# The mask ahead of the forward rows' copy, and the spectrum's copy a step later

**Profile.** The page is one execution under the profiler, slowest core; times in us unless marked ns, Lnnn a source line. Parts: engine busy times, 40 slices in busy tenths (PEclk is TensorE's granted clock), DMA queues, the critical chain, the costliest instruction groups (busy, mean ns, idle before and its releaser), DMA issues. The chain is left out here.

```text
span 3480.7 us, 65814 instructions
## 1 busy us (share of the span) xinstructions
PE 3095.8 (89%) x24560; PEld 1948.2 (56%) x24560; DVE 2698.2 (78%) x4431; ACT 1639.5 (47%) x2872; POOL 2340.2 (67%) x1288
## 2 busy tenths in 40 slices
PE   3899999999999999999998666778658999999997
PEld 2455555555555555555554566666545555556553
DVE  1899989999999999999998565778656567665661
ACT  6445445455454554653442220777315554535551
POOL 1789989999899898998998000445224556656564
PEclk9899999999999999999999888899779999999998
DMA  6456455465554654644443888653944667767658
GB/s 143 96 128 149 121 137 138 122 157 125 138 139 114 151 131 122 156 122 109 124 114 85 256 253 141 197 166 126 160 106 128 154 168 184 172 174 187 170 131 201
DMA packets 627564, 513.04 MB, mean 147 GB/s; under 512 B 111616, under 2 KB 523072, under 8 KB 626496
## 3 DMA queue, kind: packets, MB, share of 16 engines
q1 hardware_dynamic: 579120, 472.47, 55.7%
q10 hardware_dynamic: 48144, 36.57, 3.5%
HBM read 258.27 MB, written 71.30 MB: 95 GB/s over the span
## 5 line engine op out<-in xcount | busy, mean ns | idle before, releaser
L272 POOL TENSOR_TENSOR c_pr<-c_pr 128x1024 f32<-128x1024 f32 x384 | 950.5, 2475 | 95.6 <-DVE c_pr L589 68.0
L489 PE MATMUL c_p<-c_y,w_hi 64*64 64x512 f32 x1024 | 530.5, 620 | 58.6 <-DVE c_pr L589 30.4
L589 DVE SCALAR_TENSOR_TENSOR c_pr<-c_p,b3p,c_x0o 128x512 f32<-128x512 f32 x640 | 474.5, 742 | 79.6 <-PE c_p L492 56.6
L492 PE MATMUL c_p<-c_ys,w_hi 64*64 64x512 f32 x1024 | 531.0, 620 | 0.0
L491 PE MATMUL c_p<-c_ys,w_hi 64*64 64x512 f32 x1024 | 530.9, 620 | 0.0
L490 PE MATMUL c_p<-c_y,w_hi 64*64 64x512 f32 x1024 | 530.9, 620 | 0.0
L598 DVE SCALAR_TENSOR_TENSOR c_py<-c_x0o,c_w,c_py 128x512 f32<-128x512 f32 x640 | 475.8, 743 | 15.7 <-ACT c_py L402 14.9
L1799 PE MATMUL s_pc<-s_gw,s_b 128*128 128x512 f32 x960 | 431.8, 601 | 10.4 <-DMA s_gw<-s_g 8.1
L1296 POOL TENSOR_TENSOR r_out<-r_x,r_out 128x1024 f32<-128x1024 f32 x64 | 153.8, 2403 | 406.1 <-DVE r_out L1365 402.9
L464 PE MATMUL c_pf<-c_th,wf_hi 128*128 128x512 f32 x768 | 356.9, 465 | 7.0 <-DVE c_out L609 6.1
L464 PE MATMUL c_p<-c_xh,w_hi 128*128 128x512 f32 x768 | 337.0, 439 | 9.1 <-POOL c_xl L298 6.5
(11 more groups left out here) (225 smaller groups left out, 7251.8 us busy)
## 6 DMA issues: line engine op xcount, KB each, us to landing
s_gw<-s_g SPq DMA_DIRECT2D x160, 272.0 KB, 5.4
c_x<-in_x_rows_dram SPq DMA_DIRECT2D x256, 160.0 KB, 3.5
c_x0o<-c_x0e SPq DMA_DIRECT2D x256, 130.0 KB, 3.6
c_xc<-in_x_dram SPq DMA_DIRECT2D x128, 256.0 KB, 4.5
c_ys<-c_y SPq DMA_DIRECT2D x256, 128.0 KB, 3.0
c_to<-c_te SPq DMA_DIRECT2D x256, 128.0 KB, 2.5
c_xr<-in_x_dram SPq DMA_DIRECT2D x256, 128.0 KB, 2.9
x<-c_out SPq DMA_DIRECT2D x256, 128.0 KB, 2.4
```

Of the source, the lines that this page charges most:

```text
L272: pool.tensor_tensor(PR[:, 2 * k:2 * k + 2, :], PR[:, 2 * k - 2:2 * k, :], PR[:, 2 * k:2 * k + 2, :], ALU.add).then_inc(add_done, 1)
L489: pe.matmul(a[LO, :], w3[LO, k, LO], Y[LO, m.s, :], **both)
L492: pe.matmul(b[LO, :], w3[UP, k + 1, UP], YS[UP, m.s, :], **both).then_inc(w3_done, 2)
L589: dve.scalar_tensor_tensor(rows(PR[:, k, :] if k < 8 else PL[:, m.s, :]), rows(p3[(9 * m.n + k) % 4][:, :]), t.b3p[:, bass.ds(m.b, 1), k], ...
```

**Timings so far.**

| what | us |
|---|---|
| median of 3 runs (lowest, highest) | 3478.32 (3474.79, 3486.45) |
| the profiled execution: its own time, its span | 3482.48, 3480.7 |
| 2184 to 2500 us: PE / DVE / ACT / POOL busy of 316 | 241.94 / 239.24 / 227.66 / 153.80 |
| DVE in it: L1365 product x64, mean of one | 78.2, 1.221 |
| DVE in it: L1356 mask x64, mean of one | 77.7, 1.215 |
| DVE in it: L1360 ZL x63, mean of one | 43.5, 0.690 |
| DVE in it: L1351 copy of the forward rows x64, mean of one | 43.6, about 0.68 |
| POOL: L1296 subtraction x64, mean of one | 153.8, 2.403 |

**Reference program.**

```python
x_ht = dht_2d(x)                                   # x = _gn(x), 8 x 64 x 128 x 128
out_ht = spectral_pass(x_ht, weights1, size1, size2)
x_reconstructed = idht_2d(out_ht)
mask = (jnp.abs(x - x_reconstructed) > ERR_TH).astype(x.dtype)
x_refine = x * mask
x_refine_ht = dht_2d(x_refine)
out_ht = out_ht + spectral_pass(x_refine_ht, refine_weights1, size1, size2)
return idht_2d(out_ht)
```

**Change tried.** On VectorE, the mask now stands ahead of the forward rows' copy within a step. The copy of a sample's finished spectrum (`pH` to `HM`) no longer stands at the end of the step in which the last columns are made, but in step 1 of the sample after, behind the forward rows' copy; the last sample's follows the loop. The clearing of `HD` moves from step 0 to step 1 of the closing pass. VectorE's loop over the samples is written out, where the other engines keep theirs. `straight_steps` itself only moves within the file.

```diff
+def straight_steps(body):
+    for b in range(B + 1):
+        body(b, b % 2, b < B, b > 0)
...
                 for q in range(NT):
-                    if q == 0 and not here:
-                        dve.memset(HD[:, :, :, :], 0.0).then_inc(cleared, 1)
-                    if here and q == NT // 2 and not (isinstance(b, int) and b == B - 1):
+                    if here and q == NT // 2 and b < B - 1:
                         scales(b + 1, 1 - s)
+                    if at := tile_at(b, s, here, before, q, MASK):
+                        b1, s1, n = at
+                        dve.wait_ge(abs_done, NT * b1 + (n + 1))
+                        dve.scalar_tensor_tensor(pairs(s1, n), halves(pR[n % 2][:, :]), ERR_TH, pairs(s1, n),
+                                                 ALU.is_gt, ALU.mult).then_inc(masked, 1)
                     if at := tile_at(b, s, here, before, q, TO_T):
...
-                    if at := tile_at(b, s, here, before, q, MASK):
-                        b1, s1, n = at
-                        dve.wait_ge(abs_done, NT * b1 + (n + 1))
-                        dve.scalar_tensor_tensor(pairs(s1, n), halves(pR[n % 2][:, :]), ERR_TH, pairs(s1, n),
-                                                 ALU.is_gt, ALU.mult).then_inc(masked, 1)
+                    if q == 1 and b > 1:
+                        modes(b - 2)
+                        if not here:
+                            dve.memset(HD[:, :, :, :], 0.0).then_inc(cleared, 1)
...
-                    if q == NT - 1 and before:
-                        dve.wait_ge(cols_done, b)
-                        dve.tensor_copy(of_sample(HM, b - 1), pH[:, :]).then_inc(h_out, 1)
+            def modes(b):
+                dve.wait_ge(cols_done, b + 1)
+                dve.tensor_copy(of_sample(HM, b), pH[:, :]).then_inc(h_out, 1)
...
-            sample_steps(dve, body)
+            straight_steps(body)
+            modes(B - 1)
```

More of the change, by code:

```diff
@@ L1431, in load_quad_bands @@
     return n
-def straight_steps(body):
-    for b in range(B + 1):
-        body(b, b % 2, b < B, b > 0)
 def layers2_and_3(nc, t):
```

**Estimate beforehand.** Loops through several engines, with no engine full, set the refinement's pace. Per sample 1.5 us (first step), 0.3 us (next three) and 0.4 us (last four) make 2.2 us, 17 us over eight: 3461 us, range 3449 to 3474 us.

**After the run.** Run time went down by 0.55%.

The kernel after takes 3459.74 us (median of 6 runs, 3454.96 to 3470.70), the kernel before 3477.28 us beside it. The ratio is 0.9945 (95% interval 0.9930 to 0.9960), about 19 us faster by the ratio and 17.5 us by the medians.

A forecast was written before the change was run, and what follows sets the result against it.

The forecast's parts named there:

- main cause: Refinement steps: with the mask first, VectorE's forward rows' copy (about 0.6 us) runs beside TensorE's row product; mask waits totalled 49.9 us.
- How far the step would fall: Refinement steps: not to VectorE's own near 3.5 us, but to about 4.0 us a step, against 4.11 us.
- another loop: Product, GpSimd's subtraction, absolute value, next normalisation, columns' copy, ZL, product again: about 8.0 us over two steps.
- The step that failed: Sample's first step: moving the spectrum's copy ends VectorE's 0.88 us wait for columns; about 1.5 us gained per sample.
- Evenness over the samples: Refinement: 2.2 us gained per sample, over eight samples 17 us, all on the path.
- The steps with columns: Steps 4 to 7 of a sample: TensorE also has the forward columns and stays at 4.1 to 4.2 us.
- The end: Last sample: may lose a little to the load of the last weights, which waits for the last rows; no size given.

**Why the time was predicted well, and its parts were not.**

**The time and its main cause.** Predicted were 3461 us, measured 3459.74 us (ratio 0.9945 to the kernel before). The main cause is the mask's place. In each step TensorE's inverse rows wait for VectorE's mask, and VectorE's product waits for the inverse rows. With the forward rows' copy ahead of the mask, its 0.6 us lay in that loop, and VectorE idled for TensorE later in the step. With the mask first alone, and everything else of the change undone but the written-out loop, the kernel took 3465.07 us where the kernel before took 3483.25 us: ratio 0.9947, the same as the whole change within the intervals (each about 0.0015 to 0.002 wide on either side). The written-out loop alone gave 0.9999.

**How far the step would fall.** It was said that the step would not fall to VectorE's own 3.5 us, as another loop remains: from VectorE's product by way of GpSimd and ScalarE's normalisation back to the product, about 8.0 us over two steps. That held: 7.90 us over two steps after, where one step took 4.11 us before. It was shown by leaving half of ScalarE's normalisation out, in one execution of each kernel. With that the steps without columns fell to 3.5 to 3.6 us in the kernel after, and stayed at 4.09 us in the kernel before, where the mask's loop still held them.

**The step that failed: what each part of the change gives.** Of 2.2 us a sample, 1.5 us were put down to the later copy of the spectrum, as the step that held it took 5.68 us and the next 4.11 us, and only 0.7 us to the mask. Sample 3, at whose end TensorE has no long gap, took 35.36 us before. With the copy later alone it took 33.92 us, 1.4 us less, as was said. But with the mask first alone it took 32.88 us, 2.5 us less, and with both 32.64 us: once the mask is first, the later copy adds 0.2 us. The two overlap. Over samples 1 to 6 it is the same: 221.76 us before, 217.59 us with the copy alone, 211.38 us with the mask alone, 210.47 us with both. The excess of the long step was not the copy's own. With the mask first, VectorE's wait for the columns in it fell from 0.88 to 0.41 us, and the forward rows' copy of 0.6 us left it, so that it took 4.60 us. The step behind it then took 3.50 us, VectorE's bare work, and made up for the rest: 8.10 us for the pair, where it was 9.79 us before and 8.08 us with the copy moved as well. That fits a loop by way of ScalarE that spans two steps.

**Evenness over the samples, and luck.** The 2.2 us were taken for all eight samples. Sample 0 gained 1.3 us; samples 1, 3, 5 and 6 gained 1.8, 2.7, 2.6 and 3.0 us, samples 2 and 4 only 0.1 and 1.1 us. At the ends of these two TensorE stands still, before and after alike (below); that VectorE's shorter work meets a wait that stays there is likely, but no run tried it. The mean of samples 1 to 6 is 11.3 / 6 = 1.9 us. The last sample gained 6.1 us up to the copy of its spectrum, in part in the closing pass behind it: before, TensorE waited 6.83 us there for the mask, which stood behind the clearing of `HD` (3.47 us); after, it waited 0.89 us for the mask, but then 5.39 us for the forward rows' copy, which now stands behind the clearing. There both parts counted: 3.2 us with the mask alone, 3.7 us with the later copy and the later clearing. So the total came near for reasons that were not foreseen: overlapping parts gave 2.6 to 3.0 us in samples 3, 5 and 6, the other samples ahead of the last gave less than 2.2 us, and the last gave far more. That part of the agreement is luck.

**The steps with columns.** TensorE was expected to keep 4.1 to 4.2 us there. After, in sample 6, where nothing stopped it, they took 4.07, 3.95, 3.99 and 3.96 us, a little less than that; before, the first three took 4.32, 4.11 and 4.30 us.

**The end.** It was said that the last sample might lose a little to the load of the last weights. In the profiled executions of before and after, 4.2 of 16.7 us were lost behind the last copied spectrum: from it to the mixing's last products it took 49.8 us before and 54.0 us after. But the 4.2 us went into four gaps of TensorE in the mixing, 11.4 us in all after and 7.0 us before, and no row there has a weights' transfer as the end of a wait. Nor did it follow from coming sooner: with the mask first alone, the last spectrum was copied at 2486.28 us, nearly as soon as after, and the same stretch took 47.7 us, with 4.8 us in these gaps; with the copy later alone it took 46.5 us. The gaps vary from execution to execution, and the profiled execution of the kernel after is its slowest. What sets their length stays open.

**What to carry to other kernels.**

Where an engine works through a fixed order, put the operation that another engine waits for ahead of the one that only empties a buffer; the latter then runs in the time that the answer takes. A long step read in a timeline is not yet what its removal is worth: see whether the next step would catch up, and try each half of a change alone, since two halves that empty the same wait don't add up. Before counting on an engine's bare work as the new step, go round the loop that the other engines form, over as many steps as it spans.

**What had not been expected of the hardware.**

TensorE stood still where it waited for nothing that the profile shows, at much the same instructions in the kernels before and after. In the mixing, which is straight code, this came after 128 products at a time: between the gaps at 2498.29, 2506.49, 2514.62 and 2521.72 us of the kernel after lie 128, 128 and 127 recorded products, each with its weight load, and at these products the kernel's code has no wait. The Trainium skill ("Runtime: NRT & Kernel Launch", section Instruction fetch mechanics) says that instructions are refilled in blocks of 256, mostly hidden. The count agrees with 128 products and as many weight loads; if these gaps are such refills, "hidden" does not, at 2.3 to 3.4 us a gap. The DMA engines' busy share was 1.06 to 1.21 from 2490 to 2522 us; from 2526 to 2538 us, where it was 0.34 in the mean, 349 more products ran without such a gap. That transfers lengthen the gaps is possible, but no run shows it: with the mask first alone, at shares of 1.1 to 1.2 from 2490 to 2514 us, the first three gaps took 0.83, 1.17 and 2.47 us.

The kernel after, at the end of sample 4, has a gap of the same kind:

```profile
2355.64 1.08 PE L741 MATMUL r_ph<-r_cols,r_out 128*64 128x32 f32 x32
2360.20 1.52 PE L1078 MATMUL r_pz<-r_w 128*32 128x128 f32 x32 [3.48 <-issue]
```

The kernel before has 3.37 us at the same place, and both have gaps of over 4 us at the end of sample 2. These are the two places where TensorE's own loop turns back; at the end of sample 6, where it runs on, there is none. What the same section says of a taken branch fits these rows, while VectorE's loop showed no such cost. But TensorE also stood still 2.94 us within sample 2 (at 2278.34 us) and 2.99 us within sample 7 (at 2451.32 us), where no loop turns. No run wrote TensorE's loop out, so the cause stays open.

A smaller gap lies within a row of 32 products of the columns, here in the kernel after with half of the normalisation left out:

```profile
2314.56 0.25 PE L741 MATMUL r_ph<-r_cols,r_t 128*64 128x32 f32 x2
2316.12 1.12 PE L741 MATMUL r_ph<-r_cols,r_t 128*64 128x32 f32 x30 [1.30 <-issue]
```

The kernel before stops after the same two products for 0.37 us, the kernel after for 0.56 us. In these three traces, the sooner TensorE came there in its sample, the longer it stood, which is one way in which the time of shorter steps was lost again.
